# Masked graph attention on one core: the order of VectorE's shift and maximum, of TensorE's weighing, and of the last block's rows

## The diff under test

1. VectorE: in the last group of every block from the third on, the shift of the group eight earlier is issued ahead of the mask and the fold of the maximum, no longer behind them. (The very last group had this order already.)
2. VectorE: the small moves between partitions (`quads`, `peak`, `tops`) are a `tensor_reduce` over an axis of one element, no longer a `tensor_copy`.
3. TensorE: a group's 16 high-part matmuls are issued first, and wait for the high part alone; the 8 low-part matmuls follow, behind the wait for the low part.
4. The last block's rows of `x` and `masked_x` go to a buffer of their own, are loaded when that block's scores begin, and VectorE adds `blv` to the one and subtracts it from the other in groups 122 and 124. In the end, each tile then has one VectorE instruction less.
5. The last block's `part_weights` and `self_part` (ScalarE) move into its groups 4 and 5, and the two halves of `base(LB)` (VectorE) move up: one behind the shift of that block's group 6, the other behind the low part of its last group, ahead of `merge`.

```diff
 def weigh(p, k0, k1, tiles=range(QT)):
-    pe.wait_ge(lo_ready[p % 2], p // 2 + 1)
+    pe.wait_ge(hi_ready, p + 1)
     ...
-    for k, for t: high(p) x v_hi;  high(p) x v_lo;  p_lo x v_hi
+    for k, for t: high(p) x v_hi;  high(p) x v_lo
+    pe.wait_ge(lo_ready[p % 2], p // 2 + 1)
+    for k, for t: p_lo x v_hi
 ...
 def find_max(c):
     ...
-        nc.vector.tensor_copy(peak[SQ * a:SQ * (a + 1)], peak[0:SQ])
+        nc.vector.tensor_reduce(peak[SQ * a:SQ * (a + 1)], peak[0:SQ].unsqueeze(2), AX, ALU.max)
 ...
+def bias_rows(to, op):
+    dve.wait_ge(end_loaded, 32)
+    nc.vector.tensor_tensor(to, to, blv[:].unsqueeze(1).broadcast_to([P, QT, D]), op).then_inc(biased, 1)
 ...
 def finish_sums(t):
     ...
-    nc.vector.scalar_tensor_tensor(y, blv[:], sum_end[:, t, D:OW], y, ALU.mult, ALU.add)
     ...
 for t in range(NG):                     # VectorE
-    if t == NG - 1:
+    if i == GB - 1 and t > 2 * GB:
         shift_scores(t - GB)
     mask_scores(t)
     if i == GB - 1:
         running_max(t); fold_max(t // GB); find_max(t // GB)
     ...
-    if 2 * GB <= t < NG - 1:
+    if 2 * GB <= t and i < GB - 1:
         shift_scores(t - GB)
     ...
+    if t == GB * LB + 2:
+        bias_rows(x_end, ALU.add)
+    if t == GB * LB + 4:
+        bias_rows(mx_end, ALU.subtract)
 ...
     shift_scores(g + 6)                 # VectorE, last block
+    base(LB, (0,))
     low_parts(g + 5)
     ...
     low_parts(g + 7)
+    base(LB, (1,))
     merge(LB - 1)
-    base(LB)
     add_rows(LB - 1)
     moments(LB - 1)
     finish_sums(0)
     norm_shift(LB - 1)
     finish_sums(1)
     finish_rows()
 ...
 def exponentials(g):                    # ScalarE
     nc.scalar.activation(ring, ring, ACT.Exp)
+    if g == GB * LB + 4: part_weights(LB)
+    if g == GB * LB + 5: self_part(LB)
     act.wait_ge(pv_done, ...)
     nc.scalar.activation(high(g), ring, ACT.Copy)
```

More of the change, by code:

```diff
@@ L84, in build @@
         q_raw = sb("q_raw", [P, DC, QB], FP32)
+        with ExitStack() as early:
+            end_rows_in = sb("end_rows_in", [P, 2, QT, D], FP32, early)
         q_in = sb("q_in", [P, 2, 2, DC, QB], F32R)
@@ L95, in build @@
             nc, sb, pb, sem, x, mx, mask, out, q_dram, e_dram, k_hi, k_lo, v_hi, v_lo, g_val, blv, one, consts,
-            q_raw, q_in, mask_in, q_loaded, q_hi_done, q_split, mask_loaded, *prologue_ends)
+            q_raw, q_in, end_rows_in, mask_in, q_loaded, q_hi_done, q_split, mask_loaded, *prologue_ends)
 def prologue(nc, sb, pb, sem, xT, mxT, w, mask, q_dram, e_dram, k_hi, k_lo, v_hi, v_lo, g_val, blv, one, consts,
@@ L527, in attention @@
 def attention(nc, sb, pb, sem, x, mx, mask, out, q_dram, e_dram, k_hi, k_lo, v_hi, v_lo, g_val, blv, one, consts,
-              q_raw, q_in, mask_in, q_loaded, q_hi_done, q_split, mask_loaded, first, last_stores, m_lo_done, q_taken, e_done):
+              q_raw, q_in, end_rows_in, mask_in, q_loaded, q_hi_done, q_split, mask_loaded, first, last_stores, m_lo_done, q_taken, e_done):
     with ExitStack() as early:
@@ L582, in attention @@
     end_loaded, end_self_loaded, end_summed = sem("end_loaded"), sem("end_self_loaded"), sem("end_summed")
+    biased = sem("biased")
     end_steps, end_rstd_made, end_rows, end_stored = sem("end_steps"), sem("end_rstd_made"), sem("end_rows"), sem("end_stored")
@@ L592, in attention @@
     END_HIGH = 7
-    END_ROWS, END_SELF = (NG - LAG_PV - 1) % RING, (NG - LAG_PV) % RING
+    END_SELF = (NG - LAG_PV - 1) % RING
     def first_of(t, n):
         return (t - n) // GB if t >= n and (t - n) % GB == 0 and (t - n) // GB < NB else None
-    x_end, mx_end = (ring[:, END_ROWS, QT * D * n:QT * D * (n + 1)].rearrange("p (t d) -> p t d", d=D) for n in range(2))
+    x_end, mx_end = end_rows_in[:, 0], end_rows_in[:, 1]
     e_end = ring[:, END_SELF, 0:QT * EO].rearrange("p (t d) -> p t d", d=EO)
@@ L639, in end_in, with end_rows_loads @@
                 sp.wait_ge(pv_done, NG - LAG_PV)
+                sp.dma_start(e_end, e_dram[LB]).then_inc(end_self_loaded, 16)
+            def end_rows_loads():
+                sp.wait_ge(scores_ready, GB * LB)
+                sp.dma_start(x_end, x_rows[LB]).then_inc(end_loaded, 16)
                 sp.dma_start(mx_end, mx_rows[LB]).then_inc(end_loaded, 16)
-                sp.dma_start(x_end, x_rows[LB]).then_inc(end_loaded, 16)
-                sp.wait_ge(pv_done, NG - LAG_PV + 1)
-                sp.dma_start(e_end, e_dram[LB]).then_inc(end_self_loaded, 16)
             for b in range(NB + 2):
+                if b == LB:
+                    end_rows_loads()
                 mask_group(GB * b + 2)
@@ L700, in weigh @@
                 c, i = divmod(p, GB)
-                if k0 == 0 and 0 in tiles:
-                    if p in HALVED:
-                        pe.wait_ge(half_lo_ready, HALVED.index(p) + 1)
+                starts, halved = 0 in tiles, p in HALVED
+                if k0 == 0 and starts:
+                    if halved:
+                        pe.wait_ge(half_hi_ready, HALVED.index(p) + 1)
                     else:
-                        pe.wait_ge(lo_ready[p % 2], p // 2 + 1)
+                        pe.wait_ge(hi_ready, p + 1)
                     if i == 0 and 0 < c < LB:
@@ L709, in weigh @@
                         pe.wait_ge(masked, NG)
-                if k0 == GK // 2 and p in HALVED:
+                if k0 == GK // 2 and halved:
+                    pe.wait_ge(hi_ready, p + 1)
+                for k in range(k0, k1):
+                    tile = GK * i + k
+                    for t in tiles:
+                        at = slice(QB * k + P * t, QB * k + P * (t + 1))
+                        nc.tensor.matmul(sums(c, t)[:, 0:VW], high(p)[:, at], v_hi[:, tile], start=i == 0 and k == 0, stop=False)
+                        nc.tensor.matmul(sums(c, t)[:, 0:D], high(p)[:, at], v_lo[:, tile], start=False, stop=False)
+                if k0 == 0 and starts:
+                    if halved:
+                        pe.wait_ge(half_lo_ready, HALVED.index(p) + 1)
+                    else:
+                        pe.wait_ge(lo_ready[p % 2], p // 2 + 1)
+                if k0 == GK // 2 and halved:
                     pe.wait_ge(lo_ready[p % 2], p // 2 + 1)
@@ L714, in weigh @@
                     for t in tiles:
-                        o = sums(c, t)
                         at = slice(QB * k + P * t, QB * k + P * (t + 1))
[L717 to L721, removed]
+                        last = nc.tensor.matmul(sums(c, t)[:, 0:VW], p_lo[:, p % RING, at], v_hi[:, tile], start=False,
+                                                stop=i == GB - 1 and k == GK - 1)
                 return last
             def weigh_all(p):
-                weigh(p, 0, GK // 2)
-                weigh(p, GK // 2, GK).then_inc(pv_done, 1)
+                if p in HALVED:
+                    weigh(p, 0, GK // 2)
+                    weigh(p, GK // 2, GK).then_inc(pv_done, 1)
+                else:
+                    weigh(p, 0, GK).then_inc(pv_done, 1)
             for t in range(GB + 1):
@@ L781, in find_max @@
                 for a in range(1, NQ):
-                    nc.vector.tensor_copy(quads[0:SQ, a], quads[SQ * a:SQ * (a + 1), 0]).then_inc(quads_moved, 1)
+                    nc.vector.tensor_reduce(quads[0:SQ, a], quads[SQ * a:SQ * (a + 1), 0].unsqueeze(2), AX, ALU.max).then_inc(quads_moved, 1)
                 dve.wait_ge(quads_moved, (NQ - 1) * (c + 1))
@@ L786, in find_max @@
                 for a in range(1, NQ):
-                    nc.vector.tensor_copy(peak[SQ * a:SQ * (a + 1)], peak[0:SQ]).then_inc(peak_moved, 1)
+                    nc.vector.tensor_reduce(peak[SQ * a:SQ * (a + 1)], peak[0:SQ].unsqueeze(2), AX, ALU.max).then_inc(peak_moved, 1)
             def spread_max(c):
@@ L829, in row_max @@
                     own = slice(SQ * a, SQ * (a + 1))
-                    nc.vector.tensor_copy(at[own, :, 0], peak[own].rearrange("p (t n) -> p n t", n=NQ)[:, a]).then_inc(tops_full, 1)
+                    nc.vector.tensor_reduce(at[own, :, 0], peak[own].rearrange("p (t n) -> p n t", n=NQ)[:, a].unsqueeze(2), AX, ALU.max).then_inc(tops_full, 1)
                 if e < LB:
@@ L839, in row_max, with base @@
                 nc.vector.tensor_reduce(neg_max[:], at, AX, ALU.max, negate=True).then_inc(negmax_made, 1)
-            def base(e):
-                dve.wait_ge(self_made, QT * (e + 1))
-                for t in range(QT):
+            def base(e, tiles=range(QT)):
+                for t in tiles:
+                    dve.wait_ge(self_made, QT * e + t + 1)
                     own = own_values(e)[:, t, ES:ES + OW]
@@ L891, in finish_sums @@
                 y = sum_end[:, t, 0:D]
-                n = 8 * t
+                n = 7 * t
                 dve.wait_ge(end_summed, t + 1)
@@ L897, in finish_sums @@
                 dve.wait_ge(end_steps, n + 1)
-                nc.vector.scalar_tensor_tensor(y, blv[:], sum_end[:, t, D:OW], y, ALU.mult, ALU.add).then_inc(end_steps, 1)
```

(27 more changed lines are left out.)

## The computation

```python
lQ, lK, lV = masked_x @ Wlq, x @ Wlk, x @ Wlv + blv
gQ, gK, gV = masked_x @ Wgq, x_bar @ Wgk, x_bar @ Wgv + bgv      # x_bar: mean row of x
es, eV = masked_x @ Wes, masked_x @ Wev + bev
local = where(adj, lQ @ lK.T * scale, -1e9)
glob = gQ @ gK.T * scale
m = max(max(local, axis=1), glob, es)
le, ge, ee = exp(local - m), exp(glob - m), exp(es - m)
denom = sum(le, axis=1) + ge + ee
res = le / denom @ lV + ge / denom * gV + ee / denom * eV
y = x + maximum(res, masked_x)
out = layernorm(y)                                               # by row, eps 1e-5
```

## Where the time went without the edit

| | |
|---|---|
| time, median of 3 runs | 840.78 us (839.45 to 841.17) |
| profiled execution: its own time, its span | 839.47 us, 837.7 us |
| TensorE (PE) busy | 817.5 us, 98% |
| VectorE (DVE) busy | 739.6 us, 88% |
| ScalarE (ACT) busy | 365.1 us, 44% |
| GpSimd (POOL) busy | 303.7 us, 36% |
| granted TensorE clock, mean | 0.998 |

### Its profile

One profiled execution on the slowest core, in us unless ns is written; L12 is line 12 of the kernel. 1 busy time (PEld: TensorE's weight loads), 2 busy tenths in 40 slices (PEclk: granted clock), 3 DMA queues, 4 the chain that ended last, 5 costly groups with the idle time before them and its releaser, 6 DMA issues. The chain is left out here.

```text
span 837.7 us, 16189 instructions
## 1 busy us (share of the span) xinstructions
PE 817.5 (98%) x6662; PEld 807.0 (96%) x6662; DVE 739.6 (88%) x1031; ACT 365.1 (44%) x466; POOL 303.7 (36%) x244
## 2 busy tenths in 40 slices
PE   8999989999999999999999999999999999999986
PEld 8999989999999999999999999999999999999975
DVE  5744899899998999999999999999998989999998
ACT  6533044344444443544344443534444434435463
POOL 0001325343433435343444334353435434354410
PEclk9999999999999999999999999999999999999999
DMA  8487111111121020111121120212121210201120
GB/s 277 132 268 262 57 52 41 49 52 57 52 59 51 22 84 30 58 51 63 46 63 51 40 70 21 73 42 58 52 63 46 64 45 27 87 22 45 45 64 26
DMA packets 50087, 57.90 MB, mean 69 GB/s; under 512 B 4576, under 2 KB 40032, under 8 KB 50016
## 3 DMA queue, kind: packets, MB, share of 16 engines
q1 hardware_dynamic: 49744, 56.64, 22.2%
q10 hardware_dynamic: 272, 0.26, 0.1%
HBM read 44.24 MB, written 12.65 MB: 68 GB/s over the span
## 5 line engine op out<-in xcount | busy, mean ns | idle before, releaser
L694 PE MATMUL s_ps<-q_in,k_hi 128*128 128x256 f32 x2048 | 373.0, 282 | 2.3 <-DVE ring L750 2.3
L694 PEld LDWEIGHTS s_ps<-q_in,k_hi 128*128 128x128 f32 x2048 | 315.5, 188 | 2.5 <-DVE ring L750 2.5
L694 PE MATMUL s_ps<-q_in,k_lo 128*128 128x256 f32 x1024 | 288.2, 281 | 0.0
L719 PE MATMUL o_ps<-v_hi,p_hi 128*128 128x258 f32 x960 | 272.4, 284 | 4.4 <-DVE p_lo L813 3.5
L721 PE MATMUL o_ps<-v_hi,p_lo 128*128 128x258 f32 x960 | 270.9, 282 | 0.0
L720 PE MATMUL o_ps<-v_lo,p_hi 128*128 128x256 f32 x960 | 269.8, 281 | 0.0
L1015 ACT ACTIVATE ring<-ring 128x1024 f32<-128x1024 f32 x126 | 133.5, 1059 | 311.2 <-DVE ring L800 311.1
L1079 POOL MEMSET ring<- 128x1024 f32 x128 | 121.7, 956 | 395.2 <-PE o_ps L721 316.2
L750 DVE COPY_PREDICATED ring<-mask_in,s_ps 128x1024 f32<-128x1024 uint8 x128 | 170.7, 1333 | 46.6 <-PE s_ps L694 46.5
L694 PEld LDWEIGHTS s_ps<-q_in,k_lo 128*128 128x128 f32 x1024 | 192.9, 188 | 0.0
L719 PEld LDWEIGHTS o_ps<-v_hi,p_hi 128*128 128x128 f32 x960 | 181.3, 189 | 7.2 <-DVE p_lo L813 6.1
(11 more groups left out here) (143 smaller groups left out, 657.1 us busy)
## 6 DMA issues: line engine op xcount, KB each, us to landing
mask_in<-in_mask SPq DMA_DIRECT2D x128, 128.0 KB, 2.1
self_values<-e_out SPq DMA_DIRECT2D x16, 260.0 KB, 2.7
stage<-in_mxT SPq DMA_DIRECT2D x8, 512.0 KB, 4.5
queries<-q_out SPq DMA_DIRECT2D x16, 256.0 KB, 3.3
q_raw<-queries SPq DMA_DIRECT2D x16, 256.0 KB, 2.8
e_in<-self_values SPq DMA_DIRECT2D x15, 260.0 KB, 2.8
mx_in<-in_mx SPq DMA_DIRECT2D x15, 256.0 KB, 2.7
y_rows<-in_x SPq DMA_DIRECT2D x15, 256.0 KB, 2.8
```

The costliest lines, as they stand in the source:

```text
L694: last = nc.tensor.matmul(s_ps[:, j % 2, QB * k:QB * (k + 1)], a[:, c, at], q_in[:, b % 2, h, c], start=(n == 0), stop=(n == len(steps) - 1))
L719: nc.tensor.matmul(o[:, 0:VW], high(p)[:, at], v_hi[:, tile], start=first, stop=False)
```

## Forecast, written ahead of the run

The prediction took TensorE, busy 98% of the span, to bound the 16 blocks, and nearly gapless VectorE to set the end. Its sum was 840.8 - 3.8 (waits) - 1.2 (finish) = 835.8 us, range 833.6 to 838.2.

## Measured

The edit saved 1.1% of the run time.

The kernel took 840.97 us before (median of 4 runs, 839.45 to 841.22) and 830.93 us with the change (4 runs, 830.2 to 833.0). The ratio is 0.9888, with a 95% interval of 0.9867 to 0.991: the change saves some 10 us, and by the interval 7.6 to 11.2. That is about twice the forecast 5 us.

What follows compares the result with a forecast made beforehand.

Steps and rivals of the forecast that it cites:

- the border term: TensorE's 13 waits for late low parts, mostly at block borders, vanish: 3.5 us, with GpSimd's similar waits 3.8 us in the sum.
- GpSimd's low parts: TensorE's similar waits on low parts made by GpSimd: up to 0.5 us more saved.
- the replaced moves cost the same: VectorE's small moves between partitions: their replacements cost the same, so no gain or loss was counted.
- both orders remove the wait: Block border: earlier shift brings the high part some five us sooner; high-first gives the low part about 1.9 us more.
- 1.2 us for the new finish: VectorE after the last low part: `base` loses about 0.4 us, the bias instruction about 0.4 us on each of two tiles.
- half of `base` alone: Last block on VectorE: one half of `base` (0.88 us) moves into an earlier gap, saving about 0.4 us.
- The feared slower rate: TensorE's weighing: bank alternation costs 3 ns on each of 3,072 matmuls, 9 us, time 845 us; slower by over 0.2%: 0.04.

## Review

### Why the prediction was wrong in size and right in direction

**Main cause.** TensorE bounds the blocks, and stood still at 13 borders between blocks for a late low part. These waits are gone, and each of the 13 blocks became 0.49 us shorter: 6.4 us. The end of the kernel, behind the last scores, became 2.45 us shorter: 1.19 by the new finish of the last block, about 1.2 by small moves of VectorE that are no longer held up. With TensorE's old order and the late shift put back together, the border waits returned and the kernel took 835.46 us. The 8.9 us of the two traces stand against 10.0 us between the medians, whose interval is 7.6 to 11.2 us; no run isolates the rest. It may lie in the clock, which is not shown: both traces of the kernel before are of quick executions (839.47 and 839.32 us, mean granted clock 0.998), and of seven further runs of it the one at 0.998 took 839.93 us, the six at 0.993 to 0.996 took 840.09 to 841.88.

**The step that failed** was the size of the border term: the prediction put it at 3.8 us, and it measured 6.4. It took the 3.5 us that the trace lists as TensorE's matmul waits for VectorE's low parts, 13 times 0.27 us. That is the time in which no matmul was in flight. A matmul's row lasts 0.28 us, but in this stream one starts every 0.12 us; when the next is late, the row still covers 0.16 us of lost issue time. From start to start there were 0.54 us at the border instead of 0.12, and 0.23 instead of 0.12 behind the first late matmul, so 0.53 us were lost at each border. The row of the weight loads, 6.1 us in 13 times, came nearer. The other 0.3 us were counted for GpSimd's low parts. Their one wait, 1.1 us by the weight loads, lies in the last block, where TensorE now waits about as long for a high part, so nothing of it shows in the blocks.

**That the replaced moves cost the same** was the second step that failed, a term put at nothing. In the last group before the change, three copies of `quads` took 1.67 us, since the first was held for 1.29 us until a GpSimd subtraction ended; as `tensor_reduce` they take 0.51 us under the same subtraction. They are ahead of the last block's maximum, on VectorE's nearly gapless way to the end, so that about 1.2 us of the gain are theirs by the trace; no run put the moves back alone. With both orders put back and the moves left as `tensor_reduce`, the way from the last scores to the end stayed at 42.5 us, so the orders were not needed for this part. At the borders the moves count too: in that kernel the border wait was 0.30 instead of 0.47 us and the block 46.24 us. In the whole change this part adds nothing, as the wait is gone without it. With both terms at their measured size the sum would have been 840.8 - 6.4 - 1.2 - 1.2 = 832.0 us.

**That both orders remove the wait** was right, and more than needed: each does it alone. With the late shift put back alone the kernel took 831.26 us, with TensorE's old order put back alone 830.81 us, beside 830.93 us for the whole change. Their gains don't add up, since both act on the same wait.

**The end.** The prediction's 1.2 us for the new finish was right in sum (1.19), in part by luck, as the split was not. The finish put back alone gave back 0.67 us by the trace. Most of the other half is a gap of 0.38 us in VectorE's last block, which the prediction meant for half of `base` alone; TensorE's new order closes it too.

**The feared slower rate** of TensorE came, but small. The prediction gave 3 ns on each weighing matmul, 9 us in all, as the strongest way to come out slower. With the high parts first a block takes 45.93 us, with TensorE's old order and no wait 45.88 us: 0.05 us a block, 0.65 us over the last 14 blocks. That is why a block gained 0.49 us, and not the 0.53 that were lost. Once the shift is early, the high-first order thus costs slightly more than it gives in the traces, too little to be told in the time.

### What to carry to other kernels

Where matmuls overlap, read a wait of TensorE from start to start, or from the weight loads' row: the idle time between matmul rows leaves out what the last row still covers. Here it showed 0.27 us, where the weight loads showed 0.47 and the start-to-start distances 0.53. When two edits act on the same wait, the first one that works takes all of it, and only undoing them one at a time and together tells their worth. Short moves on a chain that ends in such a wait count in full, however small their share of the busy time, and a mean over many of them can hide one that was held up for over a microsecond. To time a block, take an instruction that stands at the same place in every block and in both kernels.

### What was not expected of the hardware

**VectorE held up by GpSimd.** Before the change, the maximum of two ring slots took 2.62 us in most blocks, against 1.23 for the same work elsewhere. It began under a GpSimd subtraction and ended 1.1 us after that one (timelines of VectorE and GpSimd, before the change):

```profile
621.36 2.62 DVE L760 TENSOR_TENSOR top<-ring 128x1024 f32<-128x1024 f32 x1
...
620.51 2.38 POOL L1087 TENSOR_TENSOR p_lo<-ring,p_hi 128x1024 fp32r<-128x1024 f32 x1 [3.47 <-ACT p_hi L1019]
```

With the change the high part comes sooner, GpSimd begins earlier, and little overlap is left:

```profile
619.27 1.42 DVE L780 TENSOR_TENSOR top<-ring 128x1024 f32<-128x1024 f32 x1
...
617.20 2.41 POOL L1117 TENSOR_TENSOR p_lo<-ring,p_hi 128x1024 fp32r<-128x1024 f32 x1 [2.17 <-ACT p_hi L1066]
```

This line's busy time fell from 37.7 to 22.0 us, most of the 22 us that VectorE lost, and bought nothing in the blocks: with the late shift put back alone it again took 2.50 us in a block, at the same 45.9 us per block. The Trainium skill, SBUF — State Buffer, section "Who interferes with whom", says that a VectorE instruction with two SBUF inputs contends with a GpSimd instruction that reads SBUF. The traces agree: the mask and the shift, which take an operand from PSUM, kept their 1.34 and 1.20 us under the same kind of GpSimd instruction. In the last block a small copy, too, lasted until a GpSimd subtraction ended (1.29 us instead of 0.16), and the `tensor_reduce` in its place did not (0.15 us).

**A slower clock behind one wait.** All traces have one wait of 2.2 to 2.3 us of TensorE for VectorE's mask, 8 us behind the first block's last score matmul. In the profiled execution after the change, the granted clock fell behind it, and the stretch held 33 matmuls instead of 44 (stretches of 5 us; busy time and count by engine, clock, DMA share, GB/s):

```profile
115.00:120.00 5.00, 5.00 (x33) 5.00 (x33) 4.79 (x7) 3.83 (x5) 0.00 (x0) 0.73 0.16 46
120.00:125.00 5.00, 5.00 (x44) 5.00 (x43) 5.00 (x5) 2.12 (x2) 3.37 (x2) 1.00 0.25 77
```

In it the granted clock was half, 1.2 GHz, with a matmul every 0.21 us, and the way from the first spread to the second was 41.30 us instead of 39.87 before the change. Of the seven traces, this one and that with TensorE's old order put back alone show such a stretch there, the other five, two of them of the kernel before, do not. It hides about 1.4 us of the gain when the first traces' spans are compared.
